# Cross-attention and ternary FFN: the first tile's attention split into single rows, with its first two weight pieces landed raw

### What does this kernel compute?

```python
# x: (8, 256, 256), ctx: (8, 256, 256), mask: (8, 256); all weights are ternary, w1, w2: (1024, 256), h1, h2: (1024, 1024), w3: (256, 1024)
q = layernorm(x)                                    # eps 1e-5, no gain
scores = einsum('bqd,bkd->bqk', q, ctx) / sqrt(256)
scores = where(causal, -inf, scores); scores = where(mask == 0, -inf, scores)
x = x + einsum('bqk,bkd->bqd', softmax(scores), ctx)
h = layernorm(x)
h = silu((h @ w1.T) * s1) * ((h @ w2.T) * s2)
h = gelu((h @ h1.T) * t1); h = gelu((h @ h2.T) * t2)
out = x + (h @ w3.T) * s3
```

### What does the change do?

The first tile's attention gets instructions of its own, by single rows in the order 1, 0, 3, 2, each row with a PSUM bank of its own. The first layer norm is no longer applied to the queries as a whole: only the mean is taken off (a deviation with its sign turned, and a query scale with its sign turned), and the factor rstd goes into the exponential as its scale; the row maximum is multiplied by rstd. All tiles get that folding. The mask is made on GpSimd in place of VectorE and loaded without its repeated first half. Weight pieces 0 and 1 land raw, with no copy in DRAM, in two buffers that are free then; GpSimd copies them to fp32r for the first tile, and their copies in DRAM are made later, behind pieces 9 and 10, and loaded behind piece 21. The flag of the first two pieces becomes two flags, and the first tile's gate and up products run by sequence in seven segments where there were four. In all tiles the gate and up products of chunks 0 to 2 run over 512 tokens each; before, they ran over 256 tokens of one sequence and then of the other. The fillers are set anew.

```diff
-GATE_UP_A, GATE_UP_B, HID1A, HID1B, HID1C, HID2A, HID2B, LAST = range(8)
...
+            def load_raw(n):
+                sp.dma_start(raw_pieces[n], weights_d[n]).then_inc(raw_in[n], 16)
...
             load_keys(0)
-            stage(0)
-            load_mask(0)
-            stage(1)
-            load_piece(0)
+            load_raw(0)
             load_values(0)
+            load_raw(1)
             stage(2)
-            load_piece(1)
             sp.dma_start(scales[:], scales_d).then_inc(scales_in, 16)
             stage(3)
             ahead = 2
...
+                if n in (FLAG_PIECES[HID1C][0], FLAG_PIECES[HID1C][0] + 1):
+                    stage(n - FLAG_PIECES[HID1C][0])
                 if n == FLAG_PIECES[HID1A][0]:
...
             for t in range(TILES - 2):
                 load_next(t + 2)
...
+            def make_mask(t):
+                pool.wait_ge(mask_loaded, 16 * (t + 1))
+                chain(nc.gpsimd.tensor_scalar(mask[:, :, P:KEYS], mask[:, :, P:KEYS].bitcast(I32), 0.0, MASKED,
+                                              ALU.is_equal, ALU.mult))
+                nc.gpsimd.tensor_tensor(mask[:, :, 2 * P:KEYS], mask[:, :, 2 * P:KEYS], tri[:], op=ALU.add
+                                        ).then_inc(mask_made, 1)
+                nc.gpsimd.tensor_tensor(mask[:, :, 0:P], mask[:, :, P:2 * P], tri[:], op=ALU.add
+                                        ).then_inc(mask_made, 1)
...
+            def first_weights(n):
+                pool.wait_ge(raw_in[n], 16)
+                nc.gpsimd.tensor_copy(first_pieces[n], raw_pieces[n]).then_inc(first_copied, 1)
+            make_mask(0)
+            first_rstd_of((0, 1), 2)
+            first_rstd_of((2, 3), 4)
+            first_weights(0)
+            first_rstd_of((1,), 5)
+            first_rstd_of((0,), 6)
+            first_weights(1)
+            first_rstd_of((2, 3), 8)
             for t in range(1, TILES):
                 make_rstd(t, 0)
+                make_mask(t)
                 make_rstd(t, 1)
...
+            def first_exponentials(r):
+                act.wait_ge(first_neg[r], 1)
+                cols = probs[:, r // 2, probs_cols(r)]
+                nc.scalar.activation(cols, cols, ACT.Exp, bias=neg_max[:, r:r + 1], scale=rstd[:, r:r + 1],
+                                     accum_out=row_sum[:, r:r + 1]).then_inc(first_probs[r], 1)
...
             act.wait_ge(down_free, ROWS)
             load_table(0, ACT.Exp)
-            evacuate_q(0)
-            exponentials(0)
-            act.wait_ge(probs_turned, PAIR)
-            nc.scalar.activation(probs_t[:, 1], att[1][:, 0:KEYS], ACT.Copy).then_inc(probs_evac[1], 1)
+            first_deviation(1, 1)
+            first_queries(1)
+            first_queries(0)
+            first_deviation(3, 3)
+            first_deviation(2, 4)
+            first_exponentials(1)
+            first_exponentials(0)
+            first_evacuate_probs(0)
+            test_piece(0, raw_pieces[0], raw_in[0])
+            first_exponentials(3)
+            first_evacuate_probs(3)
+            test_piece(1, raw_pieces[1], raw_in[1])
+            first_exponentials(2)
+            first_split(1)
+            first_evacuate_probs(2)
+            first_split(0)
             load_table(1, ACT.Silu)
-            for n in range(*FLAG_PIECES[GATE_UP_A]):
-                test_piece(n)
-            split_xn(0)
-            act.wait_ge(flag_mm, GATE_UP_A + 1)
-            nc.scalar.activation(flag_out[0:1], flag_bank(GATE_UP_A)[0:1], ACT.Copy,
-                                 accum_out=seg_flags[0:1, GATE_UP_A:GATE_UP_A + 1]).then_inc(flag_ready, 1)
-            for n in range(*FLAG_PIECES[GATE_UP_B]):
+            first_split(3)
+            first_split(2)
...
+                if r == 0:
+                    dve.wait_ge(moments, ROWS * (2 * (t - 1) + norm + 1))
+                    if norm:
+                        dve.wait_ge(rstd_ready, 2 * t)
+                factor = rstd[:, r:r + 1] if norm else -1.0
+                nc.vector.tensor_scalar(xn[:, r], src[:, r], mean_var[:, r, 0:1], factor,
                                         ALU.subtract, ALU.mult).then_inc(xn_ready, 1)
...
+                dve.wait_ge(maxed, ROWS * (t - 1) + 2 * b + 2)
+                cols = slice(2 * b, 2 * b + 2)
+                nc.vector.scalar_tensor_tensor(out=neg_max[:, cols], in0=row_max[:, cols], scalar=-1.0,
+                                               in1=rstd[:, cols], op0=ALU.mult, op1=ALU.mult).then_inc(neg_ready, 1)
...
+            def first_max(r):
+                dve.wait_ge(first_scores[r], 1)
+                nc.vector.tensor_tensor_reduce(out=probs[:, r // 2, probs_cols(r)],
+                                               in0=first_bank[r][:, 0:(r % 2 + 1) * P],
+                                               in1=mask[:, r // 2, probs_cols(r)], scale=1.0, scalar=FLOOR,
+                                               op0=ALU.add, op1=ALU.max, accum_out=row_max[:, r:r + 1]
+                                               ).then_inc(first_maxed, 1)
+                dve.wait_ge(first_maxed, FIRST_ROWS.index(r) + 1)
+                nc.vector.scalar_tensor_tensor(out=neg_max[:, r:r + 1], in0=row_max[:, r:r + 1], scalar=-1.0,
+                                               in1=rstd[:, r:r + 1], op0=ALU.mult, op1=ALU.mult
+                                               ).then_inc(first_neg[r], 1)
...
+            def first_attention(r, count):
+                dve.wait_ge(first_attended[r], 1)
+                nc.vector.scalar_tensor_tensor(out=x_attn[:, r], in0=first_bank[r][:, 0:EMB], scalar=inv_sum[:, r:r + 1],
+                                               in1=x_in[:, r], op0=ALU.mult, op1=ALU.add).then_inc(x_attn_done, 1)
+                dve.wait_ge(x_attn_done, FIRST_ROWS.index(r) + 1)
+                first_moments_of(r, x_attn, count)
...
-            for b in range(PAIR):
-                add_attention(0, b)
-                stats_after_attention(0, b)
-                moments_after_attention(0, b)
-            for r in range(ROWS):
-                normalise(0, 1, x_attn, r)
-            for b in range(PAIR):
-                split_xn(0, b)
+            dve.wait_ge(x_loaded[0], 16)
+            first_moments_of(1, x_in, 1)
+            first_moments_of(0, x_in, 2)
+            first_deviation(0, 2)
+            dve.wait_ge(x_loaded[1], 16)
+            first_moments_of(3, x_in, 3)
+            first_moments_of(2, x_in, 4)
+            dve.wait_ge(mask_made, 2)
+            dve.wait_ge(first_rstd, 2)
+            first_max(1)
+            first_max(0)
+            first_queries(3)
+            first_queries(2)
+            first_evacuate_probs(1)
+            dve.wait_ge(first_rstd, 4)
+            first_max(3)
+            first_inverse((0, 1), 1)
+            first_attention(1, 5)
+            first_attention(0, 6)
+            first_max(2)
+            first_normalise(1, 5)
+            first_split(1)
+            first_normalise(0, 6)
+            first_inverse((2, 3), 2)
+            first_split(0)
+            take_flag(GATE_UP_A)
+            first_attention(3, 7)
+            first_attention(2, 8)
+            take_flag(GATE_UP_B)
+            for r in (3, 2):
+                first_normalise(r, 8)
+            for r in (3, 2):
+                first_split(r)
...
-            def gate_and_up(t, chunks, dt):
-                ahead = [c for c in chunks if c < RING // 2]
-                order = [(c, b, slice(b * SEQ, (b + 1) * SEQ)) for b in range(PAIR) for c in ahead]
-                order += [(c, None, slice(0, TOK)) for c in chunks if c not in ahead]
-                for c, b, toks in order:
-                    if c == 0:
-                        pe.wait_ge(xn_split, PAIR * t + b + 1)
-                    elif c in ahead and b == 0:
...
+            def gate_and_up(t, chunks, dt, batch=None):
+                def piece(n):
+                    if t > 0 or n >= 2:
+                        return weights[:, n]
+                    return first_pieces[n] if dt == F32R else raw_pieces[n]
+                for c in chunks:
+                    toks = slice(0, TOK) if batch is None else slice(batch * SEQ, (batch + 1) * SEQ)
+                    if c == 0 and t == 0:
+                        pe.wait_ge(xn_split, 2 * (batch + 1))
+                    elif c == 0:
+                        pe.wait_ge(xn_split, ROWS + PAIR * t)
+                        for n in range(2):
+                            pe.wait_ge(loaded[n], 16)
+                    elif c < RING // 2 and t > 0:
                         pe.wait_ge(down_free, ROWS * t + 2 * c)
-                    elif b is None:
+                    elif c >= RING // 2:
                         pe.wait_ge(gated, HC * t + c - 2)
                     for which, done in ((0, gate_mm), (1, up_mm)):
                         bank = ring[(2 * c + which) % RING]
                         for k in range(EC):
```

(125 more changed lines are left out.)

173 lines of the change are left out of this document (104 added, 69 removed).

### Where does the old version spend its time?

One profiled execution on the slowest core, in us unless ns is written; L12 is line 12 of the kernel. 1 busy time (PEld: TensorE's weight loads), 2 busy tenths in 40 slices (PEclk: granted clock), 3 DMA queues, 4 the chain that ended last, 5 costly groups with the idle time before them and its releaser, 6 DMA issues.

```text
span 378.5 us, 5010 instructions
## 1 busy us (share of the span) xinstructions
PE 366.9 (97%) x1876; PEld 312.6 (83%) x1876; DVE 179.0 (47%) x424; ACT 146.9 (39%) x247; POOL 12.2 (3%) x30
## 2 busy tenths in 40 slices
PE   7886999999999999999999999999999999999996
PEld 5675788888889888888889988888889988888886
DVE  4735555234554854434545665423456572332324
ACT  2646684585141751342122653224213463121120
POOL 3010010000010001000010001000010000000000
PEclk9999999999999999999999999999999999999999
DMA  8978989971231000000061000000000100000001
GB/s 264 361 263 337 347 295 363 328 274 54 76 135 57 4 3 2 2 2 2 2 208 45 18 0 3 0 3 2 2 2 14 47 3 3 0 2 3 2 2 57
DMA packets 11953, 33.92 MB, mean 90 GB/s; under 512 B 1440, under 2 KB 7712, under 8 KB 11552
## 3 DMA queue, kind: packets, MB, share of 16 engines
q1 hardware_dynamic: 11904, 33.18, 24.8%
HBM read 31.08 MB, written 13.63 MB: 118 GB/s over the span
## 4 chain that ended last, share of the span: by engine, by line
PE 93%; DVE 2%; DMA 2%; issue 1%; ACT 1%; SPq 1%; POOL 0%; DVEq 0%; POOLq 0%
PE ring L710 62%; PE ring L689 16%; PE ring L729 8%; PE att L665 2%; PE att L646 2%; DMA mask<-in_mask 2%; PE att L636 2%; PE att L654 1%; ACT work L320 0%; DVE x_attn L473 0%; DVE stats L415 0%; PE att L748 0%; SPq L195 0%; DVE mask L440 0%; POOL rstd L286 0%
## 5 line engine op out<-in xcount | busy, mean ns | idle before, releaser
L710 PE MATMUL ring<-h_hi,weights 128*128 128x512 f32 x512 | 201.5, 394 | 0.1
L710 PE MATMUL ring<-h_lo,weights 128*128 128x512 f32 x512 | 199.5, 390 | 0.0
L710 PEld LDWEIGHTS ring<-h_hi,weights 128*128 128x128 f32 x512 | 96.1, 188 | 19.8
L710 PEld LDWEIGHTS ring<-h_lo,weights 128*128 128x128 f32 x512 | 96.2, 188 | 19.7
L359 ACT ACTIVATE act<-ring,scales 128x512 f32<-128x512 f32 x64 | 44.2, 690 | 157.1 <-PE ring L710 157.0
L526 DVE CAST h_hi<-act 128x512 fp32r<-128x512 f32 x64 | 27.3, 427 | 144.8 <-ACT act L359 131.4
L494 DVE TENSOR_TENSOR h_lo<-act,h_hi 128x512 fp32r<-128x512 f32 x96 | 66.2, 689 | 2.6
L689 PE MATMUL ring<-xn_hi,weights 128*128 128x256 f32 (+1 forms) x176 | 54.6, 333 | 1.9 <-DVE xn_lo L490 1.1
L689 PE MATMUL ring<-xn_lo,weights 128*128 128x256 f32 (+1 forms) x176 | 54.4, 332 | 0.0
L689 PEld LDWEIGHTS ring<-xn_hi,weights 128*128 128x128 f32 x176 | 33.4, 190 | 5.5 <-DVE xn_lo L490 1.6
L347 ACT ACTIVATE gate<-ring,scales 128x512 f32<-128x512 f32 x32 | 22.0, 688 | 38.1 <-PE ring L689 38.0
(11 more groups left out here) (55 smaller groups left out, 190.1 us busy)
## 6 DMA issues: line engine op xcount, KB each, us to landing
weights_staged<-in_weights SPq DMA_DIRECT2D x22, 512.0 KB, 6.2
weights<-weights_staged SPq DMA_DIRECT2D x22, 512.0 KB, 5.2
x_in<-in_x SPq DMA_DIRECT2D x8, 256.0 KB, 3.1
ctx_cols<-in_ctx_cols SPq DMA_DIRECT2D x4, 512.0 KB, 5.0
ctx_rows<-in_ctx_rows SPq DMA_DIRECT2D x4, 512.0 KB, 6.9
out_dram<-residual SPq DMA_DIRECT2D x16, 128.0 KB, 2.0
mask<-in_mask SPq DMA_DIRECT2D x4, 384.0 KB, 6.3
down_scale<-in_down_scale SPq DMA_DIRECT2D x1, 128.0 KB, 7.5
```

What stands on the lines that cost most here:

```text
L710: ins = nc.tensor.matmul(bank[:], w, part[:, k].bitcast(dt), start=(k == 0 and part is h_hi[src]), stop=(k == HC - 1 and part is h_lo[src]))
```

### How long did it take before?

| what | us |
|---|---|
| median of three executions (lowest, highest) | 379.21 (378.48, 379.67) |
| the profiled execution's own time | 380.44 |
| its span in the profile | 378.5 |
| TensorE busy with matmuls | 366.9 (97%) |
| VectorE, ScalarE, GpSimd busy | 179.0, 146.9, 12.2 |
| a weight load from its copy in DRAM, median from issue to landing | 5.2 |
| DMA over the first 100 us | 27.15 MB, mean 273 GB/s |

### Did it help?

New time over old: 1.0117, so slower.

The changed kernel takes 385.18 us (median of 10 executions, 383.42 to 386.60), the kernel before 379.88 us beside it (median of 10). The ratio is 1.0117 with a 95% interval of 1.0082 to 1.0152: slower by about 4.4 us (the medians alone differ by 5.3). Executions of one kernel differ by up to some 2%, and a profile shows one of them; so times are compared by ratios to the kernel before, and profiles by where a stage begins and ends.

What follows compares the result with a forecast made beforehand. TensorE hardly idles from the first hidden layer on, so only the stretch before it could shorten, as far as the weights keep up. Of 5.5 us gained there, the slack let about 3 through: 379.2 - 3.0 = 376.2 us, range 373.6 to 378.8.

Steps and rivals of the forecast that it cites:

- the first hidden product 4 to 5 us earlier: Start of the hidden layer on TensorE, 43.32 us before: claimed 4 to 5 us earlier, not all reaching the end.
- The sum: Head of the kernel: 5.5 us gained, less later second-sequence rows and three branches; hidden layer 4 to 5 us earlier.
- three more branches: First tile's gate and up products: three added branches, estimated to cost 0.4 us each.
- The first gate product starts near 18 us: Row work ahead of TensorE's first gate product: start moves from 23.65 us to near 18, 5.5 us gained.
- The second sequence's rows come later: First tile's row work: later second-sequence rows give back some of the 5.5 us; no size of their own given.
- The end gains what the slack allows: Flag LAST, waiting for weight piece 21: sum possible at 88.5 to 90.5 us, runs at 92.2; end gains about 3 us.
- The way to the other side: Short new branches each stall like the 2.73 us one: 8 us against 5.5 gained, about 381.5 us; chance of slower 0.11.

### Why was the prediction wrong?

**The main cause.** The prediction had the first hidden product 4 to 5 us earlier; in the profile it came 3.9 us later, 47.25 for 43.32. What follows it took no longer than before (334.7 us for 335.2), so the loss lies ahead of it. The main cause that the runs show is the new order of instructions, worth about half of the loss: the row order put the second sequence behind the first on VectorE, and the third weight flag behind chunk 3 on TensorE. The second sequence was split at 31.2 us (23.2 before), so ScalarE's first gate activation, which needs both sequences, began at 32.9 us (27.4), and about 1 us of that (an estimate: its product was done near 31.9) lies with two weight tests ahead of it on ScalarE. From there ScalarE, VectorE and the flags paced TensorE: 22.0 us from first gate to first hidden product, for 19.7. With nothing but these orders altered, that stretch took 17.9 us, and the ratio to the kernel before fell from 1.0117 to 1.0058, a step of 0.59% with a noise of 0.46%. With the third flag's tests and sum alone taken earlier it was 1.0064; the two can't be told apart in time, so how the half divides between late rows and late flag stays open.

**The sum.** It ran: 5.5 us gained ahead of the first gate product, less what the second sequence's rows cost and 0.4 us for each of three more branches; the hidden layer 4 to 5 us earlier. The branches alone leave 4.3 us, so the 5 doesn't follow and the rows were priced at 0.3 us at most. In the profiles the larger miss is the first term: the first gate product came 1.6 us later and not 5.5 earlier, while the stretch behind it grew by 2.3 us where the sum gave it 0.5 to 1.5.

**"The first gate product starts near 18 us": this step failed first.** It started at 25.3 us, and with none of the changes tried before 23.3. The mask, issued 1.1 us earlier, landed 0.7 us earlier, with the keys and the raw pieces in flight beside it; the three GpSimd instructions took 3.4 us where VectorE's mask work took 1.5, and the first rstd, which was to leave the path, stood behind them for another 1.1. The first row maximum came 2.5 us later than before. From there to the first gate product the split rows took 11.7 us where the whole tile had taken 12.6: only 0.9 us was won, as row 0's normalisation, its factor ready at 20.5 us, stood on VectorE behind row 1's split until 22.3. With the mask back on VectorE and the keys loaded first, the first gate product started at 23.75 us, where it had been before the change (23.65). On page "GPSIMD Engine Reference", section 4.1 "Engine selection", the Trainium skill has GpSimd about twice as slow in two-input work and near line rate in one-input work. For two inputs the traces roughly agree (0.72 us for VectorE's 0.42 at 256 elements a partition); for the one-input pass, int32 to fp32 at 512 elements, they do not: 1.94 us for 0.44.

**"The second sequence's rows come later", priced at next to nothing.** The direction was right, the size failed: those rows came 8.0 us later than before. The prediction did not read the order of the instructions on VectorE: row 3's attention, ready at 20.4 us, was taken up at 24.2 because rows 1 and 0 stood ahead of it with waits of 1.7 and 0.9 us.

**What this late head costs at the end** is not settled by the times. With the mask back on VectorE and nothing else altered, the first gate product came 2.0 us earlier in the profile and the span was 1.6 us shorter, but over ten executions the ratio stayed at 1.0128; a gain of 1.5 us lies at the edge of the intervals. In the kernel before, the mask on GpSimd moved the first gate product by 1.6 us and the span not at all (378.1 for 378.5), and the ratio by 0.32% with an interval of 0.9988 to 1.0076, which holds no change as well as 2 us.

**The other half of the loss** went when the orders, the mask, the keys and the fillers were mended together: 0.9982 (0.9952 to 1.0012). Without those fillers the same kernel took 1.0037, and its first sixteen products 3.2 us for 2.1. So the fillers' step is 0.55% with a noise of 0.43%, while the step that the mask and the keys made before it (1.0058 to 1.0037) is within the noise: most of this half goes with the fillers, that is with TensorE's pace. The change had cut the fillers ahead of the first gate product from 28 to 17, and with the rows early TensorE stood idle for 2 us shortly ahead of it. In the change as it was, 16 more fillers alone showed no gain (1.0131, 1.0069 to 1.0192); the fillers with the rows early, but without the mask and the keys, weren't run. And with all of it mended the kernel is about as fast as before: the interval ends at 0.5% below it, where the forecast was 0.8%.

**"The end gains what the slack allows", set by the flag of the last weights.** This limit was never reached: TensorE summed that flag at 96.3 us, later than before (92.2), without a wait. No run tests the argument, which needs an earlier hidden layer.

**The way to the other side**, three more instruction stalls of 2.7 us at the new branches, had the direction but not the mechanism, and 2.3 us where 4.4 were measured. The pauses behind the flags were 1.0, 0.8 and 0.4 us, and the old stall of 2.7 us was gone.

### What carries over to other kernels?

A chain split over several engines is priced by each engine's instruction order: an instruction that is ready waits for all that stand ahead of it on its engine, with their waits. Ask of a split what needs all of its parts: here ScalarE's first gate activation needed the last row, and bringing the first row forward was worth nothing to it. And whoever reorders a stage has to look again at the fillers, flags and tests that were placed to fit the old order.

### What did the runs show of the hardware?

The granted clock in the records can miss a slow stretch. The same eight score passes took 2.93 us in the change, with a clock of 0.50 recorded, and 2.93 us in the run with rows 3 and 2 early, with 1.00 recorded (the last three figures are the clock, the DMA share and GB/s; the change first):

```profile
10.00:11.00 1.00, 0.95 (x2) 0.84 (x3) 0.00 (x0) 0.00 (x0) 0.92 (x2) 0.50 1.22 474
```

```profile
10.00:11.00 1.00, 1.00 (x3) 0.82 (x3) 0.00 (x0) 0.00 (x0) 0.92 (x2) 1.00 1.19 454
```

With fillers in the wait they took 1.47 us. So the duration of like matmuls is the better sign of TensorE's level, 1.2 or 2.4 GHz. The Trainium skill, on page "TensorE: Matmul & The Clock Gate", Part 1, warns that the clock's trace events have been seen to be unreliable; these rows agree.

When a load lands varies from one execution to another, and its place in the queue counts too. With the change's order of loads the mask, issued at 1.72 us behind the queries, landed at 6.96 to 8.72 us in five profiles; issued half a microsecond later, behind the keys, it landed at 9.53 to 10.15 in three. So a microsecond or two in the head of a single profile can be the loads' alone.
